# A linear-attention and FFN sandwich on eight cores: transposed inputs, a folded first norm and fixed PSUM homes

## The chip, the cores and the metric

One Trainium2 chip, all eight cores; each core computes one of the eight batch elements with the same program and no traffic between cores. The metric is the device time of the slowest core in microseconds (us). The engines are PE (matrix multiplication), DVE (vector), ACT (scalar), POOL (GpSimd) and SP (which here only starts DMAs). A profile is of one execution, on its slowest core.

## What is computed

For each core x is 4096 x 1024, float32:

```
h   = layernorm(x)                         (no affine part)
q, k, v = split(h @ W_qkv)                 16 heads of 64
k   = layernorm of k over each head's 64
y   = chunked causal linear attention:  y_t = q_t S + tril(q k^T) v,  S += k^T v
x1  = x + layernorm(y @ W_o)
g   = layernorm(layernorm(x1), gamma, beta)
z   = qlinear(gelu(qlinear(g, w1, b1)), w2, b2)
out = x1 + layernorm(z)
qlinear: activations to 8-bit integers by their row's absolute maximum,
         weights to -1, 0, 1 by the mean of |w|
```

W_qkv is 1024 x 3072, W_o 1024 x 1024, w1 4096 x 1024, w2 1024 x 4096, all float32 in HBM.

## The kernel before

The work is tiled by 128 rows of x, T = 32 tiles, in two stages. Each engine has its own program, written out in order by hand, with semaphores between them; loops run with t the tile whose attention is done, u = t + 1 the tile that is projected and f = t + 2 the tile that is normed.

**Attention.** For tile f, DVE takes the statistics of x (`ln1`, lines 434 to 437), ACT the root, DVE the reciprocal (`ln1_r`), ACT writes h1 in bfloat16 (`h1`, L722), and SP turns it with a transposing DMA (L914) into h1f, the stationary operand of the projections (`proj`, L282: K and Q whole, V in two halves; 16 matmuls of 512 columns each). ACT copies K and Q out of PSUM (L749, L765), SP turns both with transposing DMAs (L909, L927), PE makes the scores (L293), DVE masks them (L472), PE adds state and scores times v (L308, L316), updates the state (L325) and projects with W_o (L340). k's norm is a square on ACT (L757), a sum (L480), a root and a factor on v (L489). `x1` (L454) adds the normed result to x in place, `ln3` takes the next statistics (L461). SP stores x1 to HBM (L903), waits for that store, and loads the next x into the same of four buffers (L921). PSUM consists of three pairs of banks (PP), handed out in turn by number (nK, nQ, nV, nSC, nY, nWO, nF), with one semaphore s_fr a pair, and PZ for the state.

**Weights beside it.** w1 and w2 are read twice, in 32 pieces of 128 x 1024 each, a sum of |w| (on ACT, L792) first, then a quantisation: POOL writes lt = (w < -th) (L1006, two buffers), DVE (w > th) - lt (L500) into one of four small buffers, SP turns that with a transposing DMA (L933, L937) into w1p or w2p. The DMAs of the pieces are POOL's (L1022, twelve buffers; four from the 97th piece on, when w2p takes the place of eight). `line`, `cost` and `share` spread the pieces over the tiles: six sums a tile at first, three or four quantisations at the end. DVE's quantisations stand at three places of a tile's program.

**Filling.** DVE centres W_k by head as its eight chunks land (L635 to L640), POOL loads W_q and W_v with conversion to bfloat16, ACT sums W_o's rows (L838), POOL subtracts the means (L995, 2.83 us each) and only then starts on the pieces.

**FFN.** x1 is read back tile by tile from tile 0. `front_a` and `front_b` norm and quantise; SP turns the result; `ffn1` (L364) fills four slabs of 1024 columns, ACT applies gelu (L800), DVE finds the maximum (L569) and quantises (L586, L591), SP turns it, `ffn2` (L376) runs 64 matmuls a tile, and DVE and ACT finish norm and sum. The first tile's `ffn1` is woven into the last attention tile.

Of the kernel before, what the change touches and what calls it, by code (L numbers as in the profile page):

```python
# [21 lines left out]
def build(NT=4096):  # L22
# [5 lines left out]
    x_h = nc.dram_tensor("x", [NT, D], F32, kind="ExternalInput").ap()  # L28
    wqkv_h = nc.dram_tensor("w_qkv", [D, 3 * D], F32, kind="ExternalInput").ap()
    wo_h = nc.dram_tensor("w_o", [D, D], F32, kind="ExternalInput").ap()  # L30
    w1_h = nc.dram_tensor("w1", [HID, D], F32, kind="ExternalInput").ap()
    b1_h = nc.dram_tensor("b1", [1, HID], F32, kind="ExternalInput").ap()
    w2_h = nc.dram_tensor("w2", [D, HID], F32, kind="ExternalInput").ap()
# [7 lines left out]

# [13 lines left out]
    O_H1T = O_X + 16384  # L55
    O_H1F = O_H1T + 2048
    O_KT = O_H1F + 4096
    O_KF = O_KT + 4096
    O_QF = O_KF + 4096
    O_QT = O_QF + 4096  # L60
    O_V = O_QT + 2048
# [5 lines left out]
    O_PC = O_JUNK + 1024  # L67
    O_LT = O_PC + 16384
    O_WQT = O_LT + 4096
    O_MASK = O_WQT + 4096  # L70
    O_ONES = O_MASK + 256
    O_B1R = O_ONES + 512
# [5 lines left out]
    w1p = at("w1p", O_W1, [4, HID], BF16)  # L78
    w1q = w1p.bitcast(FP8).rearrange("p b (n e) -> p b n e", e=2)
    w2p = at("w2p", O_W2, [16, D], BF16)  # L80
    w2q = w2p.bitcast(FP8).rearrange("p b (n e) -> p b n e", e=2)
    kst = at("kst", O_W1, [8, 1024], F32)
    wost = at("wost", O_W2, [8, 1024], F32)
    xs = at("xs", O_X, [4, 1024], F32)
    h1t = at("h1t", O_H1T, [1024], BF16)
    h1f = at("h1f", O_H1F, [2, 8, 128], BF16)
    kt = at("kt", O_KT, [2, 1024], BF16)
    kf = at("kf", O_KF, [2, 8, 128], BF16)
    qf = at("qf", O_QF, [2, 8, 128], BF16)
    qt = at("qt", O_QT, [1024], BF16)  # L90
# [3 lines left out]
    scT = at("scT", O_SC, [2, 8, 128], BF16)  # L94
    ksq = at("ksq", O_KSQ, [1024], F32)
    junk = at("junk", O_JUNK, [512], BF16)
    pc = at("pc", O_PC, [4, 1024], F32)
    pc2 = at("pc2", O_W2, [8, 1024], F32)
    lt = at("lt", O_LT, [2, 1024], BF16)
    wqtp = at("wqtp", O_WQT, [4, 512], BF16)  # L100
    wqt = wqtp.bitcast(FP8).rearrange("p i (n e) -> p i n e", e=2)
    mask = at("mask", O_MASK, [128], BF16)
    ones = at("ones", O_ONES, [128], F32)
    b1r = at("b1r", O_B1R, [1024], BF16)
    st = at("st", O_ST, [512], F32)
    iid = at("iid", O_KSQ, [128], I32)
    b1w = at("b1w", O_SC, [1024], F32)
    b1hi = at("b1hi", O_Y, [1024], BF16)
    b1lo = at("b1lo", O_SBD, [1024], BF16)
# [11 lines left out]
    xq1f = [at("xq1f0", O_WQT, [9, 128], BF16), at("xq1f1", O_H1F, [9, 128], BF16)]  # L121
# [10 lines left out]
    bn1, mv1, sd1, r1, nb1 = cols(12), cols(4), cols(2), cols(2), cols(2)  # L132
# [3 lines left out]
    kcm = cols(32)  # L136
# [25 lines left out]

    def nSC(t, g):
        return 3 + 7 * t + 2 + g

    def nY(t):
        return 3 + 7 * t + 5

    def nWO(t):
        return 3 + 7 * t + 6  # L170

    def nF(t, s):
        if t == 0:
# [13 lines left out]
    s_fr = [sem(f"pair_emptied{i}") for i in range(3)]  # L187

    def emptied(n, h=1):
        return 2 * (n // 3) + 1 + h  # L190

    def before(n, h=1):
        return 2 * (n // 3) - 1 + h

    s_xld = [sem(f"x_loaded{i}") for i in range(4)]
    s_xst = [sem(f"x1_stored{i}") for i in range(4)]
    s_ost = [sem(f"out_stored{i}") for i in range(4)]
    s_kld = [sem(f"wk_loaded{i}") for i in range(8)]
    s_old = [sem(f"wo_loaded{i}") for i in range(8)]
    s_qld, s_vld = sem("wq_loaded"), sem("wv_loaded")  # L200
    s_kc, s_osum, s_oc = sem("wk_centred"), sem("wo_summed"), sem("wo_centred")
    s_b1 = sem("b1_loaded")
    s_b1s = sem("b1_split")
    s_b1r = sem("b1_rows")
    s_cst, s_iota, s_S0 = sem("constants"), sem("iota"), sem("state_zero")
    s_bn1, s_sd1, s_r1, s_h1 = sem("ln1_stats"), sem("ln1_sd"), sem("ln1_r"), sem("h1")
    s_sd2, s_bn3, s_sd3 = sem("ln2_sd"), sem("ln3_stats"), sem("ln3_sd")
    s_ksq, s_ksr, s_ksd = sem("k_squares"), sem("k_sums"), sem("k_sd")
    s_h1tp = [sem(f"h1_transposed{i}") for i in range(2)]
    s_ktp = [sem(f"k_transposed{i}") for i in range(2)]  # L210
    s_qtp = [sem(f"q_transposed{i}") for i in range(2)]
    s_K, s_Q, s_V = sem("pe_k"), sem("pe_q"), sem("pe_v")
    s_sc, s_Y, s_upd, s_wo = sem("pe_scores"), sem("pe_y"), sem("pe_state"), sem("pe_wo")
    s_S = sem("state_out")
    s_wld = [sem(f"piece_loaded{i}") for i in range(12)]
    s_abs, s_lt, s_q = sem("piece_summed"), sem("piece_lt"), sem("piece_quantized")
    s_wtp = [sem(f"piece_transposed{i}") for i in range(4)]
# [4 lines left out]
    s_f1, s_f2 = sem("pe_ffn1"), sem("pe_ffn2")  # L222
# [6 lines left out]
    gap = 12  # L229
    line = [("sum", 0, j) for j in range(NWP)] + [("sum", 1, j) for j in range(gap)]  # L230
    for j in range(NWP - gap):
        line += [("sum", 1, gap + j), ("quant", 0, j)]
    line += [("quant", 0, j) for j in range(NWP - gap, NWP)]
    line += [("quant", 1, j) for j in range(NWP)]
    cost = {"sum": 1.0, "quant": 1.75}
    share = sum(cost[p[0]] for p in line) / (T - 2)
    plan = [[] for _ in range(T)]
    spent = 0.0
    for p in line:
        plan[min(int(spent / share), T - 3)].append(p)  # L240
        spent += cost[p[0]]
# [5 lines left out]
    nsum = [sum(1 for p in pieces[:q] if p[0] == "sum") for q in range(len(pieces))]  # L247
    nqua = [sum(1 for p in pieces[:q] if p[0] == "quant") for q in range(len(pieces))]
# [14 lines left out]
    def piece_src(p):  # L263
        j = p[2]
        if p[1] == 0:
            return w1_h[j * 128:(j + 1) * 128, :]
        return (w2_h[(j // 4) * 128:(j // 4 + 1) * 128, :]
                .rearrange("p (e b n) -> p e b n", e=2, b=4)[:, :, j % 4, :])
# [4 lines left out]
    def pe_program(PE):  # L273
        def proj(u, n, c0, sem_done, halves=(0, 1)):
            hf = h1f[:, u % 2]
            for h in halves:
                if before(n, h) > 0:
                    PE.wait_ge(s_fr[n % 3], before(n, h))
                for kk in range(8):
                    if u == 0 and c0 == 1024 and h == 0:  # L280
                        PE.wait_ge(s_kc, kk + 1)
                    mi = PE.matmul(half(n, h), lhsT=hf[:, kk, :],  # L282
                                   rhs=wqkv[:, kk, c0 + h * 512:c0 + (h + 1) * 512],
                                   start=(kk == 0), stop=(kk == 7))
                mi.then_inc(sem_done, 1)
# [96 lines left out]
        for i in range(-1, T):  # L382
# [37 lines left out]
            if t >= 0:  # L420
                out_proj(t)
# [635 lines left out]
```

## Time and profile before

| | us |
|---|---|
| three runs | 1645.88, 1654.95, 1665.46 |
| median | 1654.95 |
| profiled execution: span of its slowest core | 1659.4 |
| the other cores' spans | 1617.2 to 1650.0 |
| PE, DVE, ACT, POOL busy in the span | 1463.2, 1100.9, 637.7, 295.3 |

The profiled execution's own time is not given apart from its span. A matmul's busy time is modelled, so a busy PE is not PE at its peak; idle time of an engine that bounds nothing costs nothing. "PEclk" is the granted TensorE clock as a share of its upper level. The DMA share counts the time of packets against 16 engines, and packets of several queues overlap, so it can exceed 1.

### The profile page before, as it was taken

The page shows a single profiled execution, that of the slowest core. Times are in us where ns is not written, and L with a number is a line of the kernel's source. Part 1 is how long each engine was busy: PE and PEld are TensorE (multiplying, and loading weights), DVE is VectorE, ACT ScalarE, POOL GpSimd, SP SyncE. Part 2 cuts the span into 40 slices and gives each one's busy share as a digit, 9 for nine tenths or more (in the row PEclk, how much of TensorE's full clock was granted, in tenths as well). Part 3 has the DMA queues.
Part 4 walks back from the last instruction along what each step waited for, and adds up shares of the span by engine and source line. Part 5 has one row for each costly group of instructions (what it writes and reads, how often), then busy time and mean ns, then how long its engine had stood idle before and what let it go on. Part 6 is the DMA issues. An engine that isn't in the chain of part 4 may idle for free.

```text
span 1659.4 us, 24788 instructions; the slowest of 8 cores (1617.2 to 1659.4 us)
## 1 busy us (share of the span) xinstructions
PE 1463.2 (88%) x8180; PEld 666.0 (40%) x8180; DVE 1100.9 (66%) x1836; ACT 637.7 (38%) x1009; POOL 295.3 (18%) x218
## 2 busy tenths in 40 slices
PE   0566878748999988879999999999999999999997
PEld 0232434324544444333444444444444444444443
DVE  6222536525788877557877777676768777777764
ACT  0445866525755544332323232323223232323231
POOL 1251105333566766200000000000000000000000
PEclk9877989878999999989999999999999999999999
DMA  9778999999999999923342524343343434253332
GB/s 216 178 200 241 251 190 209 192 153 224 237 236 234 240 212 173 190 59 84 76 99 59 116 59 102 72 96 80 80 94 78 97 60 114 58 107 68 89 73 64
DMA packets 351581, 226.61 MB, mean 137 GB/s; under 512 B 314200, under 2 KB 314200, under 8 KB 351456
## 3 DMA queue, kind: packets, MB, share of 16 engines
q1 hardware_dynamic: 329360, 147.95, 46.1%
q0 software_dynamic: 22096, 77.08, 18.1%
q8 instruction: 68, 1.11, 0.3%
q14 instruction: 57, 0.47, 0.1%
HBM read 119.03 MB, written 33.55 MB: 92 GB/s over the span
## 4 chain that ended last, share of the span: by engine, by line
PE 68%; DMA 15%; ACT 4%; SPq 3%; issue 3%; DVE 3%; DVEq 2%; POOL 2%; ACTq 1%; POOLq 0%
PE pz L376 27%; PE pp L364 27%; PE pp L282 10%; DMA h1f<-h1t 6%; DMA xs<-x 3%; DMA x1s<-xs 3%; PE pp L340 2%; PE pp L355 1%; SPq L909 1%; DMA qf<-qt 1%; ACT pc L792 1%; DVEq L443 1%; SPq L937 1%; DMA pc<-w 1%; POOL wo L995 1%
## 5 line engine op out<-in xcount | busy, mean ns | idle before, releaser
L282 PE MATMUL pp<-wqkv,h1f 128*128 128x512 bf16 x1536 | 372.8, 399 | 140.8 <-DMA h1f<-h1t 117.0
L364 PE MATMUL pp<-w1p,xq1f 128*128 128x512 fp8e4 x2048 | 459.3, 383 | 0.0
L376 PE MATMUL pz<-w2p,xq2f 128*128 128x512 fp8e4 x2048 | 447.1, 379 | 0.0
L376 PEld LDWEIGHTS pz<-w2p,xq2f 128*128 128x128 bf16 x2048 | 200.4, 98 | 241.6
L364 PEld LDWEIGHTS pp<-w1p,xq1f 128*128 128x128 bf16 x2048 | 196.4, 99 | 245.8 <-issue 23.0
L282 PEld LDWEIGHTS pp<-wqkv,h1f 128*128 128x128 bf16 x1536 | 150.4, 102 | 332.9 <-issue 179.5
L569 DVE TENSOR_REDUCE st<-gsb 128x1 f32<-128x1024 f32 x128 | 152.5, 1213 | 130.6 <-ACT gsb L800 130.2
L806 ACT ACT_TABLE_LOAD x31 | 39.8, 1283 | 469.5 <-DVE st L608 469.5
L1006 POOL TENSOR_SCALAR lt<-pc,st 128x1024 bf16<-128x1024 f32 x64 | 182.9, 2857 | 191.4 <-DVE wqtp L500 118.9
L800 ACT ACTIVATE gsb<-pp,st 128x1024 f32<-128x1024 f32 x128 | 142.2, 1111 | 106.2 <-PE pp L364 100.3
L340 PE MATMUL pp<-wo,yf 128*128 128x512 bf16 x512 | 118.2, 385 | 14.4 <-ACT yf L777 14.4
L1022 POOL DMA_DIRECT2D pc<-w x128 | 83.0, 649 | 136.9 <-ACT pc L792 92.5
L472 DVE TENSOR_TENSOR scT<-pp,mask 128x1024 bf16<-128x1024 f32 x64 | 75.3, 1218 | 43.2 <-PE pp L293 43.2
L591 DVE TENSOR_SCALAR xq2t<-gsb 128x1024 bf16<-128x1024 f32 x128 | 88.8, 694 | 19.0 <-issue 1.0
L500 DVE SCALAR_TENSOR_TENSOR wqtp<-pc,st,lt 128x1024 fp8e4<-128x1024 f32 x64 | 88.1, 1377 | 14.5 <-POOL lt L1006 6.0
L586 DVE TENSOR_SCALAR gsb<-gsb,st 128x1024 f32<-128x1024 f32 x128 | 95.7, 748 | 2.5
L434 DVE BATCH_NORM_STATS2 st<-xs 128x6 f32<-128x512 f32 x32 | 22.0, 689 | 113.1 <-DMA xs<-x 113.0
L340 PEld LDWEIGHTS pp<-wo,yf 128*128 128x128 bf16 x512 | 50.6, 99 | 76.3 <-issue 18.2
L601 DVE SCALAR_TENSOR_TENSOR zb<-pz,st,b2b 128x512 f32<-128x512 f32 x64 | 47.8, 747 | 42.2 <-PE pz L376 42.2
L792 ACT ACTIVATE pc<-pc 128x1024 f32<-128x1024 f32 x64 | 67.2, 1051 | 20.1 <-DMA pc<-w 19.6
L777 ACT CAST yf<-pp 128x512 bf16<-128x512 f32 x64 | 34.4, 588 | 79.7 <-PE pp L316 79.7
L715 ACT ACTIVATE st<-st 128x1 f32<-128x1 f32 x32 | 9.3, 290 | 136.7 <-DVE st L437 136.7
(98 smaller groups left out, 1181.6 us busy)
## 6 DMA issues: line engine op xcount, KB each, us to landing
pc<-w POOLq DMA_DIRECT2D x128, 512.0 KB, 8.9
xs<-x SPq DMA_DIRECT2D x32, 512.0 KB, 5.7
x1s<-xs SPq DMA_DIRECT2D x32, 512.0 KB, 6.4
xs<-x1s SPq DMA_DIRECT2D x32, 512.0 KB, 3.8
out<-xs SPq DMA_DIRECT2D x32, 512.0 KB, 3.0
kst<-w_qkv SPq DMA_DIRECT2D x8, 512.0 KB, 18.4
wqkv<-w_qkv POOLq DMA_DIRECT2D x2, 2048.0 KB, 38.7
wost<-w_o POOLq DMA_DIRECT2D x8, 512.0 KB, 19.2
```

Of the source, the lines that this page charges most:

```text
L282: mi = PE.matmul(half(n, h), lhsT=hf[:, kk, :], rhs=wqkv[:, kk, c0 + h * 512:c0 + (h + 1) * 512], start=(kk == 0), stop=(kk == 7))
L340: mi = PE.matmul(half(n, h), lhsT=yf[:, kk, :], rhs=wo[:, kk, h * 512:(h + 1) * 512], start=(kk == 0), stop=(kk == 7))
L364: mi = PE.matmul(half(n, h), lhsT=xf[:, kk, :], rhs=w1q[:, kk % 4, c0:c0 + 512, kk // 4], start=False, stop=(kk == 7), skip_group_check=True)
L376: mi = PE.matmul(PZ[:, h * 512:(h + 1) * 512], lhsT=xq2f[:, t % 2, kk, :], rhs=w2q[:, kk % 16, h * 512:(h + 1) * 512, kk // 16], start=(kk ...
L500: V.scalar_tensor_tensor(out=wqt[:, j % 4].rearrange("p n e -> p e n"), in0=piece_buf(q)[0].rearrange("p (e n) -> p e n", e=2), scalar=c1( ...
L569: V.tensor_reduce(out=c1(amq, s), in_=gsb[:, s * 1024:(s + 1) * 1024], axis=AX.X, op=ALU.max, apply_absolute_value=True)
L586: V.tensor_scalar(out=g, in0=g, scalar1=s2, scalar2=M32, op0=ALU.mult, op1=ALU.add)
L591: V.tensor_scalar(out=xq2t[:, s * 1024:(s + 1) * 1024], in0=g, scalar1=M32, scalar2=None, op0=ALU.subtract).then_inc(s_xq2, 1)
L792: A.activation(out=buf, in_=buf, func=AF.Abs, accum_out=c1((acc1, acc2)[p[1]], p[2])).then_inc(s_abs, 1)
L800: A.activation(out=gsb[:, s * 1024:(s + 1) * 1024], in_=pair(n)[:], func=AF.Gelu, scale=c1(dq1, t % 2)).then_inc(s_fr[n % 3], 2)
L1006: GP.tensor_scalar(out=lt[:, j % 2], in0=buf, scalar1=c1(nth, p[1]), scalar2=None, op0=ALU.is_lt).then_inc(s_lt, 1)
L1022: GP.dma_start(out=dst, in_=piece_src(p)).then_inc(s_ld, 16)
```

## The change

The host also lays x out transposed in blocks (xt) and gives w1 and w2 transposed. The first norm is not computed as h1 any more: the mean is taken out of W_qkv (each column less its mean over the input dimension, made with a matmul against 1/1024), so that PE projects x itself in bfloat16, loaded by POOL with conversion. The row's factor drops out where a norm follows: k's and the output's norm get other terms (ka, kb, oa) for their epsilon. Four DMA transposes a tile and those of the weights go; k is turned by PE with an identity, Q is projected turned, for two tiles at once. Each product has its own PSUM home: PA scores and y, PB K, Q and V in turn, PC the output projection, PZ turned k and the state. A third of the first 48 sums goes to DVE. The FFN takes tiles 28 to 31 first, whose x1 still lies in SBUF, then 0 to 27. The core of the diff ("..." for what is left out):

```diff
-    O_H1T = O_X + 16384
+    O_XT = O_X + 16384
...
-    w1q = w1p.bitcast(FP8).rearrange("p b (n e) -> p b n e", e=2)
+    w1q = at("w1q", O_W1, [8, HID], FP8)
+    w2q = at("w2q", O_W2, [32, D], FP8)
...
+    PA, PB, PC = PP
+    def order(j):
+        return (j + T - 4) % T
+    def fpair(n):
+        return PP[(1, 2, 1)[n] if n < 3 else n % 3]
...
+    lead = 16
+    alone = [("sum", 0, j) for j in range(NWP)] + [("sum", 1, j) for j in range(lead)]
...
+    first, end = 1, T - 2
+    per_sum = 1 / 5.6
+    per_quant = (end - first - len(alone) * per_sum) / (2 * NWP)
...
+    on_dve = {p for a, p in enumerate(alone) if a % 3 == 2}
...
+        def proj_q(p, part, h):
...
+            for b in range(2):
+                j = 4 * part + 2 * h + b
+                for kk in range(8):
+                    mi = PE.matmul(PB[:, h * 512 + b * 256:h * 512 + b * 256 + 256
+                                      ].rearrange("p (a n) -> p a n", a=2),
+                                   lhsT=wqkv[:, kk, j * 128:(j + 1) * 128],
+                                   rhs=xt[:, s0:s0 + 2, kk, :],
...
+        def turn_k(u):
+            PE.wait_ge(s_ko, 2 * u + 2)
...
+            for j in range(8):
+                mi = PE.transpose(PKT[:, j * 128:(j + 1) * 128],
+                                  kt[:, u % 2, j * 128:(j + 1) * 128], ident[:])
...
         for i in range(-1, T):
             t, u = i, i + 1
+            p, part = (i + 2) // 2, i % 2
+            if t >= 0:
+                scores(t, 0)
             if u < T:
-                PE.wait_ge(s_h1tp[u % 2], 16 * (u // 2 + 1))
-                proj(u, nK(u), 1024, s_K)
+                proj_k(u)
...
+            if t >= 0:
+                scores(t, 1)
...
+                    proj_q(p, part, 0)
+                turn_k(u)
+                if 2 * p < T:
+                    proj_q(p, part, 1)
...
             if t >= 0:
                 attend(t)
                 if t < T - 1:
                     state(t)
             if u < T:
-                proj(u, nV(u), 2048, s_V, (1,))
+                proj_v(u)
...
     def dve_program(V):
+        def k_ready(kk):
+            V.wait_ge(s_cm, 8)
+            V.tensor_tensor(out=wqkv[:, kk, 1024:2048], in0=stg1[:, kk], in1=PC[:],
+                            op=ALU.subtract).then_inc(s_kc, 1)
...
         for i in range(-1, T + 1):
             t, u, f = i, i + 1, i + 2
+            if 0 <= t < T:
+                masked(t, 0)
+            if t >= 1:
+                x1(t - 1)
...
+            if t >= 1:
+                ln3(t - 1)
...
+            if 0 <= t < T:
+                masked(t, 1)
+            if u < T:
+                k_sums(u)
...
+            for p in plan[t] if 0 <= t < T else []:
+                if p[0] == "quant":
+                    quant_piece(p)
+                elif p in on_dve:
+                    piece_sum(p)
+            if f < T:
+                ln1(f)
+            if u < T:
+                v_scaled(u)
...
     def sp_program(SP):
...
+            if 1 <= t <= T - 4:
+                n = t + 3
+                SP.wait_ge(s_x1, 2 * t)
+                SP.dma_start(out=rows(x1_h, t - 1), in_=xs[:, (t - 1) % 4]
+                             ).then_inc(s_xst[(t - 1) % 4], 16)
+                SP.wait_ge(s_xst[n % 4], 16 * (n // 4))
+                SP.wait_ge(s_bn3, t)
+                SP.dma_start(out=xs[:, n % 4], in_=rows(x_h, n)).then_inc(s_xld[n % 4], 16)
...
     def pool_program(GP):
+        def xt_load(n):
+            if n >= 4:
+                GP.wait_ge(s_V, 2 * (n - 4) + 2)
+            GP.dma_start(out=xt[:, n % 4], in_=xt_h[n * 128:(n + 1) * 128, :].rearrange(
+                "p (k n) -> p k n", k=8)).then_inc(s_xtl[n % 4], 16)
```

In the filling, SP loads the 1024 columns of K, then Q into two float32 staging areas (`stg1`, `stg2`), V and W_o behind them into the same places as `k_ready` and `q_ready` free them. DVE centres K by head, ACT casts each chunk (`w_cast`), PE forms the column means from the casts (`col_mean`), DVE subtracts them (`k_ready`, `q_ready`, `v_ready`, 24 in all) and adds W_o's row means (`o_ready`, four before and four after the first tile's second mask; half of the sums on ACT fall inside that tile). The plan of the pieces comes to 5 or 6 sums in each of tiles 1 to 8, 3 quantisations and up to 2 sums in each of tiles 9 to 16 (2 quantisations in tile 9, 4 in tile 14), and 3 quantisations in each of tiles 17 to 29 (4 in tile 22); tile 19 is the first with only four buffers.

## Rows read from the trace of the kernel before

**Rows 1.** Busy time by stretch; the first line names the columns.

```profile
core 5: us, PE busy (x) PEld busy (x) DVE busy (x) ACT busy (x) POOL busy (x), PEclk, DMA share, GB/s
0.00:108.70 108.70, 34.31 (x167) 14.95 (x168) 39.80 (x58) 28.34 (x48) 37.32 (x38) 0.87 0.78 180
108.70:710.90 602.20, 504.04 (x3606) 244.45 (x3604) 374.71 (x579) 331.65 (x691) 258.01 (x180) 0.92 1.07 215
710.90:767.80 56.90, 42.45 (x201) 17.45 (x202) 36.16 (x68) 18.73 (x25) 0.00 (x0) 0.85 0.25 66
767.80:1659.40 891.60, 882.45 (x4209) 389.14 (x4206) 650.19 (x1133) 258.95 (x246) 0.00 (x0) 1.00 0.37 83
```

**Rows 2.** Timeline of PE where the parts change: start us, us, line.

```profile
103.05 6.07 PE L340 MATMUL pp<-wo,yf 128*128 128x512 bf16 x16 [13.24 <-ACT yf L777]
...
707.25 3.62 PE L340 MATMUL pp<-wo,yf 128*128 128x512 bf16 x16
...
767.66 4.70 PE L376 MATMUL pz<-w2p,xq2f 128*128 128x512 fp8e4 x21
```

**Rows 3.** Busy time by stretch, columns as in rows 1.

```profile
405.12:420.96 15.84, 15.84 (x121) 7.82 (x120) 12.12 (x19) 11.17 (x24) 6.95 (x7) 1.00 1.09 274
...
567.78:583.46 15.68, 15.68 (x121) 7.76 (x120) 14.01 (x20) 8.92 (x20) 10.77 (x6) 1.00 1.13 240
108.70:143.20 34.50, 16.33 (x123) 7.92 (x122) 8.34 (x14) 18.94 (x41) 4.75 (x9) 0.84 1.03 321
143.20:235.00 91.80, 78.04 (x529) 37.48 (x530) 44.44 (x81) 65.28 (x133) 15.35 (x24) 0.91 0.99 228
```

**Rows 4.** Waits of DVE, PE, 108.7 to 710.9: us, times, longest.

```profile
DVE st L434 <- DMA xs<-x: 110.7, 15, 24.2
...
PE pp L282 <- DMA h1f<-h1t: 65.8, 8, 20.7
```

**Rows 5.** Chain of waits, 300 to 400 us: start, us, what.

```profile
328.89 20.35 DMA x1s<-xs
349.36 16.52 DMA xs<-x
```

**Rows 6.** Groups by line and shape: busy us, mean ns, idle before.

```profile
L1006 POOL TENSOR_SCALAR lt<-pc,st 128x1024 bf16<-128x1024 f32 x64 | 182.9, 2857 | 191.4 <-DVE wqtp L500 118.9 <-DMA pc<-w 34.0 <-DVEq L523 33.4
L569 DVE TENSOR_REDUCE st<-gsb 128x1 f32<-128x1024 f32 x128 | 152.5, 1213 | 130.6 <-ACT gsb L800 130.2 <-issue 0.4
...
L500 DVE SCALAR_TENSOR_TENSOR wqtp<-pc,st,lt 128x1024 fp8e4<-128x1024 f32 x64 | 88.1, 1377 | 14.5 <-POOL lt L1006 6.0 <-DMA w2p<-wqtp 4.8 <-DMA w1p<-wqtp 2.2
L1022 POOL DMA_DIRECT2D pc<-w x128 | 83.0, 649 | 136.9 <-ACT pc L792 92.5 <-DVE wqtp L500 39.9 <-issue 3.7
...
L792 ACT ACTIVATE pc<-pc 128x1024 f32<-128x1024 f32 x64 | 67.2, 1051 | 20.1 <-DMA pc<-w 19.6
...
L454 DVE SCALAR_TENSOR_TENSOR xs<-pp,st,xs 128x512 f32<-128x512 f32 x64 | 45.1, 746 | 2.7 <-issue 0.4
...
L722 ACT ACTIVATE h1t<-xs,st 128x1024 bf16<-128x1024 f32 x32 | 39.7, 1241 | 12.2 <-DVE st L444 12.1
...
L489 DVE TENSOR_TENSOR vt<-pp,st 128x1024 bf16<-128x1024 f32 x32 | 39.2, 1225 | 16.5 <-PE pp L282 16.2
...
L777 ACT CAST yf<-pp 128x512 bf16<-128x512 f32 x64 | 34.4, 588 | 79.7 <-PE pp L316 79.7
...
L308 PE MATMUL pp<-qf,sbd 128*128 128x128 bf16 x256 | 21.7, 233 | 5.8 <-DVE scT L472 5.8
```

**Rows 7.** Timeline of DVE during filling, the last chunk of W_k.

```profile
34.02 1.22 DVE L635 TENSOR_REDUCE st<-kst 128x16 f32<-128x1024 f32 x1 [0.29 <-DMA kst<-w_qkv]
...
35.57 1.23 DVE L640 TENSOR_TENSOR wqkv<-kst,st 128x1024 bf16<-128x1024 f32 x1
```

**Rows 8.** Timeline of POOL and of DVE near 549 us.

```profile
547.13 2.85 POOL L1006 TENSOR_SCALAR lt<-pc,st 128x1024 bf16<-128x1024 f32 x1
...
549.14 1.27 DVE L500 SCALAR_TENSOR_TENSOR wqtp<-pc,st,lt 128x1024 fp8e4<-128x1024 f32 x1
```

More of the change, by code:

```diff
@@ L226, in build @@
                                             sem("ln5_r"), sem("zn"), sem("out_ready"))
[L229 to L236, printed above, removed]
-    plan = [[] for _ in range(T)]
[L238 to L241, printed above, removed]
+    lead = 16
+    alone = [("sum", 0, j) for j in range(NWP)] + [("sum", 1, j) for j in range(lead)]
+    mixed = []
+    for j in range(0, NWP - lead, 2):
+        b = 3 * j // 2
+        mixed += [("sum", 1, lead + j), ("quant", 0, b), ("quant", 0, b + 1),
+                  ("sum", 1, lead + j + 1), ("quant", 0, b + 2)]
+    mixed += [("quant", 0, j) for j in range(3 * (NWP - lead) // 2, NWP)]
+    mixed += [("quant", 1, j) for j in range(NWP)]
+    first, end = 1, T - 2
+    per_sum = 1 / 5.6
+    per_quant = (end - first - len(alone) * per_sum) / (2 * NWP)
+    plan = [[] for _ in range(T)]
+    spent = float(first)
+    for p in alone:
+        plan[int(spent)].append(p)
+        spent += per_sum
+    for p in mixed:
+        plan[min(int(spent), end - 1)].append(p)
+        spent += per_quant if p[0] == "quant" else 0.0
     last_sum = [max(i for i in range(T) if ("sum", k, NWP - 1) in plan[i]) for k in range(2)]
@@ L815, in act_program @@
         A.wait_ge(s_cst, 1)
-        ln1_sd(0)
-        h1(0)
+        for g in range(4):
+            A.dma_start(out=b1w[32 * g:32 * g + 1].rearrange("p (c n) -> p c n", c=2),
+                        in_=b1_h.rearrange("o (c g n) -> o c g n", c=2, g=4)[:, :, g, :]
+                        ).then_inc(s_b1, 16)
+        for g in range(16):
+            w_cast(g)
         for i in range(-1, T):
-            t, u, f = i, i + 1, i + 2
+            t, u = i, i + 1
+            p, part = (i + 2) // 2, i % 2
+            now = [w for w in plan[t] if w[0] == "sum" and w not in on_dve] if t >= 0 else []
             if t >= 1:
                 ln2_sd(t - 1)
-            if f < T:
-                ln1_sd(f)
+            for w in now[:1]:
+                piece_sum(w)
             if u < T:
                 k_out(u)
+                k_square(u)
             else:
                 gelu(0, 0)
-            if f < T:
-                h1(f)
-            if u < T:
-                k_square(u)
             if t >= 1:
@@ new lines, in sp_program @@
+        for kk in range(8):
+            SP.wait_ge(s_kc, kk + 1)
+            SP.dma_start(out=stg1[:, kk], in_=chunk(kk, 2048)).then_inc(s_st1[kk], 16)
+        for kk in range(8):
+            SP.wait_ge(s_qc, kk + 1)
+            SP.dma_start(out=stg2[:, kk], in_=rows(wo_h, kk)).then_inc(s_st2[kk], 16)
+        for n in (2, 3):
+            SP.dma_start(out=xs[:, n], in_=rows(x_h, n)).then_inc(s_xld[n], 16)
+        for t in range(T):
+            if 1 <= t <= T - 4:
+                n = t + 3
+                SP.wait_ge(s_x1, 2 * t)
@@ L963, in sp_program @@
                 SP.wait_ge(s_out, t)
[L964 removed]
+                SP.dma_start(out=rows(out_h, order(t - 1)), in_=xs[:, (t - 1) % 4]
                              ).then_inc(s_ost[(t - 1) % 4], 16)
```

759 lines of the change are left out of this document (385 added, 374 removed).

## The prediction

> **What bounds the kernel now.** I read the table of busy time by stretch first, cut where the trace itself changes its work. The cuts are PE's end of the first output projection (its 16 matmuls from 103.05 take 6.07; I cut at 108.7 us), its end of the 31st (707.25 + 3.62 = 710.9 us), and the first w2 matmul of the FFN (767.66; I cut at 767.8 us) [rows 2]. So there are four parts: filling, 108.7 us; thirty attention tiles, 602.2 us; the hand-over, 56.9 us; and the FFN, 891.6 us [rows 1]. The reader should see two things there. In the FFN part PE is busy for 882.45 of 891.6 us at a granted clock of 1.00, that is its upper level of 2.4 GHz: nothing that the other engines save can shorten it. In the attention part PE is busy for 504.0 of 602.2 us, DVE for 374.7, ACT for 331.7, at a clock of 0.92: there no engine is the limit on the average. A tile takes 602.2 / 30 = 20.07 us.
>
> Next the same view for single tiles: the one from 405.12 to 420.96 takes 15.84 us with PE busy throughout, and the one from 567.78 takes 15.68 us [rows 3]. So the work needs some 15.85 us a tile, and 4.2 us a tile, 127 us in all, are stalls and the low clock that follows them. The list of waits names them: PE waited 65.8 us for the transposing DMA of h1, and DVE 110.7 us for x [rows 4]. The chain of waits shows how they hang together: the store of x1 took 20.35 us and the load of the next x into the same buffer 16.52 us, one after the other, before the norm, h1, its transposition and the projections could begin [rows 5]. Both belong to a DMA system that is never free: its share is 1.07 of sixteen engines in the attention part at 215 GB/s [rows 1], though it moved 321 GB/s in the stretch from 108.7 [rows 3]. I put the difference down to the transposing transfers, of which the slow stretches hold most; no row here separates them.
>
> **The change, part by part.** The FFN's loop, its PSUM rotation (apart from the first four slabs) and its DMAs keep their number and order of work; w1q and w2q are read from another layout by matmuls of the same shape. I cost that at nothing: 891.6 us stays.
>
> *Attention tiles, PE.* The projections keep their columns. Q now goes as 32 matmuls of 256 columns a tile in place of 16 of 512. Sixteen of 512 take 3.62 us [rows 2], so the bounds are 0 (time goes by columns) and +3.6 us (as dear as 512 each); I take 0, since the eight 128-column matmuls of L308 take 21.7 / 256 x 8 = 0.68 us [rows 6], which is time by columns and not by count. Turning k adds eight such matmuls: +0.68; from below nothing, from above eight at 3.62 / 16 = 1.8 us. Scores and Q are cut in two, three more breaks that I estimate at 0.1 us each. PE needs 15.85 + 0.68 + 0.3 = 16.8 us a tile.
>
> *DVE.* A tile with three quantised pieces has 14.01 us of DVE work (the tile from 567.78 in [rows 3]). The change removes the reciprocal and one small operation of the first norm and adds three small ones with two drains, about +0.4; two half scalings of v for one whole, +0.1: 14.5 us. But the three quantisations of a tile, which stood apart, now stand one behind the other, and GpSimd prepares them through two lt buffers. The third comparison starts only when the first quantisation is done and, in the last eleven quantising tiles, behind a piece's issue (0.65 us): 0.65 + 2.86 = 3.5 us, while the second quantisation fills 1.38 of it [rows 6]. DVE stands for 2.1 us, with hand-overs by semaphore, which I estimate at 0.2 us each, some 2.7: 17.2 to 17.3 us a tile there. Queued behind it on DVE are the next norm and the scaling of v, for which PE's next K waits. With twelve buffers the issue falls away: 1.5 us, 16.3, under PE's 16.8; I take 17.0 for those ten tiles. By the new plan two tiles (14 and 22) have four pieces: +3.5 each.
>
> *ACT.* The tile from 405.12 with two sums has 11.17 us [rows 3]. h1 goes (L722, 1.24) and the copy of turned k comes (two of 0.59 from L777, 1.2); four sums at 1.05 and an estimated 0.2 for reading the result, instead of two, add 2.5: 13.6 us, under 16.8. One sum in three of the first 48 goes to DVE, at 1.21 (L569) [rows 6]: two a tile in tiles without quantisation, 14.5 - 4.1 + 2.4 = 12.8 us. Covered.
>
> *GpSimd and the queues.* Three comparisons and issues are 10.5 us a tile, the xt load's issue about 1: covered by 17. SP loses all transposes of the attention part (h1, k, q and 64 of the weights). Bytes a tile in the first part: 5.6 pieces, x and x1 of 0.52 MB, xt of 0.26 written, 4.25 MB; in 16.8 us 253 GB/s, under the 321 seen [rows 3] but above the 228 of the stretch from 143.2. I take it as hidden; the lower rate is a rival. A converting load of xt alone is not in the trace: from below it costs nothing (it is issued three tiles ahead), from above, if it came as late as the 20.35 us store, still nothing, as three tiles are 50 us.
>
> *The x ring.* Store and load of x stay in series on SP. x1 is done about 0.4 + 1.2 + 1.7 us (a score half; one mask, as large as L489's product; L454 twice with its reciprocal [rows 6]) into a tile, and the norm that wants the next x now stands last on DVE, some 13 us into the next tile instead of at its head. So store plus load have 16.8 + 13 - 3.5 = 26 us before anything waits; without transposes I expect half of that.
>
> Sum of the attention part: 8 tiles x 16.8 + 10 x 17.0 + 11 x 17.3 + two extra pieces 7 + the last tile 16.8 = 134 + 170 + 190 + 7 + 17 = 518 us, for 602.2 before.
>
> *Filling.* DVE centres a chunk of W_k in 34.02 to 36.80, 2.78 us [rows 7]. Eight chunks and the b1 split: first chunk at about 7 us, done at 31. The last cast and column mean: 33. Then 24 subtractions with PSUM of 1.23 us each (as L489 [rows 6]): K until 43, the norm 45, Q until 55, sums of k, V until 66.5. PE has Q done meanwhile; V, its scaling and the first tile, inside which the four last row sums of W_o on ACT (1.25 each by the same) and their additions on DVE fall, bring the first output projection to an end at about 91 us, for 108.7. The loads behind it are four blocks of weights of 4.2 MB, four xt and two x tiles of 0.52 MB, 20 MB; at 321 GB/s they end at 62 us, at 180 GB/s, the mean of the old filling [rows 1], at 111. I take 91 and keep 85 to 115.
>
> *Hand-over.* The FFN's first norm still follows the last scaling of v; only the scores of the last tile come earlier, and the FFN's first four tiles wait for no reload of x1. 56.9 becomes about 50; between 42 and 57.
>
> Total: 91 + 518 + 50 + 891.6 = 1551 us for the span of 1659.4. That span is of one profiled execution, 4.4 us above the median of the runs shown, 1654.95; I take 4 off: **1547 us**.
>
> **A rule weighed.** Row first: the quantisation that began at 549.14 took 1.27 us although GpSimd's comparison ran from 547.13 to 549.98 [rows 8]. The Trainium skill ("SBUF — State Buffer", "Who interferes with whom") says that a DVE instruction with two SBUF inputs and a GpSimd one that reads SBUF hold a port pair exclusively, the other blocking. By it each third comparison would wait for the second quantisation, up to 1.38 - 0.65 = 0.7 us in 21 tiles, and the sum would be up to 1562; I give that 0.1, inside the forecast's chance. These rows do not bear the rule out: by it the quantisation would have waited until 549.98.
>
> **The rivals.** (1) *DMA becomes the bound of tiles 1 to 16.* At 228 GB/s [rows 3] 4.25 MB take 18.6 us, +1.7 a tile: 1574. For it: the share is already above 1. Against: 321 GB/s were moved before, and the transposing transfers go. (2) *Single homes expose hand-overs.* One pair now serves K, Q and V in turn, each half handed over three times a tile through ACT or DVE; if each PE wait cost 0.4 us at five places, +2 us a tile: 1547 + 31 x 2 = 1609. Against: between two uses of a half lie at least 1.8 us of PE work and a copy takes 0.59 [rows 6]. (3) *The stalls stay under another name.* x still goes store, then load; if the waits of DVE for x, 110.7 us [rows 4], stayed and only filling and hand-over gained, 1655 - 25 = 1630 to 1650. (4) *Slower: the x ring sets the pace.* If store and load took 20.35 + 16.52 = 36.9 us [rows 5] throughout tiles 1 to 18, a tile would last 36.9 + 3.5 - 13 = 27.4 us: + 18 x 10.4, 1735. It decides from 32.5 us on, where the time is the old one. For it: bursts of six pieces share the DMA engines with x. Against: without transposes the stretch from 108.7 was fast.
>
> **How the numbers follow.** The forecast has 0.64 (its own range 1515 to 1585: filling 85 to 115, a tile 16.5 to 17.6), rival 1 0.12, rival 2 0.11, rival 3 0.07, rival 4 0.06. What a measurement tells from no change is about 1%, 16.5 us. Faster by more than that hold the forecast and rivals 1 and 2, 0.87; rival 3 is mostly within it, with the milder ring 0.06; slower 0.07. The range 1510 to 1620 leaves out rivals 3 and 4 and small tails.
>
> **What would show it.** Right: the FFN part again some 892 us; attention tiles of 16.7 to 17.5 us with PE busy above 95% at a clock near 1.00; no DVE wait for x; a wait of DVE for lt once a tile, 2 to 3 us in the last eleven; the end of the first output projection near 91 us. Wrong: PE waits for q, k or v copies in every tile (rival 2), DMA share high with ACT waiting for pieces (rival 1), DVE's norm waiting for x (rivals 3 and 4), or a filling beyond 115 us because the weights come late.

## The result and the profile after

The kernel after takes **1555.9 us** (median; 1555.5 to 1556.0 in three executions), the one before on the same chip 1660.2: a ratio of **0.939, 95% interval 0.933 to 0.945**. I had predicted 1547, in 1510 to 1620. Ranges of times are of executions in which no die's granted clock was lower than the other's, and the traces shown are of cores of such a die.

The profiled execution has a span of 1554.5 us, 104.9 less than before. The first view is busy time by stretch, cut, to within 0.2 us, at the same places as [rows 1]: the end of the first output projection, of the 31st, the first w2 matmul. Columns after the length: busy time (instructions) of PE, its weight loads, DVE, ACT, POOL; clock, DMA share, GB/s.

```profile
0.00:89.40 89.40, 55.27 (x296) 23.52 (x296) 71.06 (x94) 47.80 (x64) 16.97 (x38) 0.94 0.89 263
89.40:610.40 521.00, 499.72 (x4293) 292.78 (x4292) 397.83 (x657) 317.44 (x634) 272.37 (x211) 0.99 0.65 197
610.40:662.85 52.45, 42.10 (x202) 17.38 (x202) 35.98 (x68) 18.72 (x25) 0.00 (x0) 0.84 0.18 32
662.85:1554.50 891.65, 882.42 (x4208) 389.18 (x4206) 650.45 (x1133) 258.85 (x246) 0.00 (x0) 1.00 0.37 83
```

Against [rows 1]: filling 108.7 to 89.4, attention 602.2 to 521.0, hand-over 56.9 to 52.5, FFN unchanged. In the attention part PE is busy as long as before (499.7 and 504.0); what went is its idle time, and with it the low clock: 0.92 to 0.99. The DMA share fell from 1.07 to 0.65.

Next the list of waits of the kernel after: who waited for whom, us in total, times, longest.

```profile
DVE scT L565 <- PE pp L333: 40.9, 13, 6.4
...
DVE w2q L601 <- POOL lt L1080: 32.8, 12, 2.9
...
DVE w1q L601 <- POOL lt L1080: 28.5, 10, 3.2
...
PE pp L267 <- DVE vt L582: 19.6, 19, 4.3
```

[Rows 4] had 110.7 us of DVE waiting for x and 65.8 of PE waiting for h1; neither is there any more. DVE's wait for GpSimd's comparison (lt) has grown from 6.0 us [rows 6] to 61.3, 22 times about 2.8. The timelines show how it reaches PE; first DVE's and then POOL's, in tile 14, one of the two with four quantizations of weight pieces (start, us, engine, line, what, [idle before <- releaser]):

```profile
324.30 1.28 DVE L601 SCALAR_TENSOR_TENSOR w1q<-pc,st,lt 128x1024 fp8e4<-128x1024 f32 x1 [2.81 <-POOL lt L1080]
...
327.95 1.29 DVE L582 TENSOR_TENSOR vt<-pp,st 128x512 bf16<-128x512 f32 x2
```

```profile
316.38 3.73 POOL L1080 TENSOR_SCALAR lt<-pc,st 128x1024 bf16<-128x1024 f32 x1 [3.31 <-DVE w1q L601]
320.06 0.58 POOL L1113 DMA_DIRECT2D pc<-w2t  x1
320.64 0.53 POOL L1113 DMA_DIRECT2D pc<-w1t  x1
321.20 3.00 POOL L1080 TENSOR_SCALAR lt<-pc,st 128x1024 bf16<-128x1024 f32 x1
```

The third comparison waits for the first quantization, which frees its buffer; the fourth follows the third and two issues. Behind the fourth quantization stand the norm and the scaling of v, and PE waits for that. Rows of PE and the window of its second matmul group give the price:

```profile
324.10 0.40 PE L333 MATMUL pp<-qf,kf 64*128 64x128 bf16 x8
328.79 6.26 PE L267 MATMUL pp<-wqkv,xt 128*128 128x512 bf16 x16 [4.29 <-DVE vt L582]
...
335.31 1.92 PE L286 MATMUL pp<-xt,wqkv 128*128 128x256 bf16 x16
...
340.62 3.63 PE L316 MATMUL pp<-wqkv,xt 128*128 128x512 bf16 x16
```

```profile
328.79:334.98 6.19, 6.19 (x16) 2.07 (x18) 4.56 (x8) 0.59 (x1) 5.44 (x6) 0.56 0.81 256
```

After 4.29 us without work the next sixteen matmuls ran at a granted clock of 0.56, near the lower level of 0.5, and took 6.26 us; sixteen of the same shape take 3.63 where no gap stands before them, as at 340.62. 16.55 + 4.29 + 2.63 make the 23.5 us that this tile lasts.

### The profile page after: what moved, and what is told of

It reads as the page before. It is cut to its first block, busy times and chain, and to the rows that moved or that the text cites. A ratio compares the mean times of both kernels' runs of the same rounds, so it can differ in the third digit from the quotient of the medians.

```text
span 1554.5 us, 26152 instructions; the slowest of 8 cores (1546.2 to 1554.5 us)
## 1 busy us (share of the span) xinstructions
PE 1479.5 (95%) x8996; PEld 722.9 (47%) x8996; DVE 1155.3 (74%) x1950; ACT 642.8 (41%) x969; POOL 289.3 (19%) x248
## 3 DMA queue, kind: packets, MB, share of 16 engines
q0 software_dynamic: 23984, 77.11, 17.7%
## 4 chain that ended last, share of the span: by engine, by line
PE 77%; DVE 5%; issue 5%; DVEq 4%; DMA 3%; POOL 3%; ACT 2%; ACTq 0%; POOLq 0%; SPq 0%
PE pp L421 29%; PE pz L433 28%; PE pp L267 6%; PE pp L316 4%; PE pp L286 3%; PE pp L381 3%; POOL lt L1080 3%; DMA pc<-w1t 3%; DVEq L530 2%; PE pp L412 1%; DVE w2q L601 1%; ACT cbf L828 1%; DVEq L497 1%; DVE vt L582 1%; DVE scT L565 1%
## 5 line engine op out<-in xcount | busy, mean ns | idle before, releaser
L421 PE MATMUL pp<-w1q,xq1f 128*128 128x512 fp8e4 x2048 | 458.8, 382 | 0.0
L433 PE MATMUL pz<-w2q,xq2f 128*128 128x512 fp8e4 x2048 | 447.1, 379 | 0.0
L433 PEld LDWEIGHTS pz<-w2q,xq2f 128*128 128x128 bf16 x2048 | 200.4, 98 | 241.6
L421 PEld LDWEIGHTS pp<-w1q,xq1f 128*128 128x128 bf16 x2048 | 196.3, 98 | 245.5 <-issue 22.3
L267 PE MATMUL pp<-wqkv,xt 128*128 128x512 bf16 x512 | 121.1, 391 | 19.7 <-DVE vt L582 19.6
L286 PE MATMUL pp<-xt,wqkv 128*128 128x256 bf16 x1024 | 122.7, 273 | 0.0
L316 PE MATMUL pp<-wqkv,xt 128*128 128x512 bf16 x512 | 117.9, 384 | 2.1 <-ACT qf L874 2.0
L286 PEld LDWEIGHTS pp<-xt,wqkv 128*128 128x128 bf16 x1024 | 96.7, 98 | 14.1 <-issue 0.6
L267 PEld LDWEIGHTS pp<-wqkv,xt 128*128 128x128 bf16 x512 | 49.0, 100 | 81.0 <-issue 29.7
L316 PEld LDWEIGHTS pp<-wqkv,xt 128*128 128x128 bf16 x512 | 48.0, 99 | 57.7 <-issue 4.8
L860 ACT CAST kt<-pp 128x512 bf16<-128x512 f32 x64 | 37.5, 586 | 81.9 <-PE pp L267 81.3
L601 DVE SCALAR_TENSOR_TENSOR w2q<-pc,st,lt 128x1024 fp8e4<-128x1024 f32 x32 | 45.6, 1450 | 32.8 <-POOL lt L1080 32.8
```

The source lines that it names most:

```text
L267: mi = PE.matmul(hb(PB, h), lhsT=xt[:, u % 4, kk, :], rhs=wqkv[:, kk, 1024 + h * 512:1536 + h * 512], start=(kk == 0), stop=(kk == 7))
L286: mi = PE.matmul(PB[:, h * 512 + b * 256:h * 512 + b * 256 + 256].rearrange("p (a n) -> p a n", a=2), lhsT=wqkv[:, kk, j * 128:(j + 1) * 128],
L316: mi = PE.matmul(hb(PB, h), lhsT=xt[:, u % 4, kk, :], rhs=wqkv[:, kk, 2048 + h * 512:2560 + h * 512], start=(kk == 0), stop=(kk == 7))
L421: mi = PE.matmul(hb(ps, h), lhsT=xf[:, kk, :], rhs=w1q[:, kk, c0:c0 + 512], start=False, stop=(kk == 7), skip_group_check=True)
L433: mi = PE.matmul(PZ[:, h * 512:(h + 1) * 512], lhsT=xq2f[:, t % 2, kk, :], rhs=w2q[:, kk, h * 512:(h + 1) * 512], start=(kk == 0), stop=(k ...
```

## The experiments

**What is left above PE's own time.** On the kernel after, DVE's order alone:

```diff
+            now = plan[t] if 0 <= t < T else []
+            qs = [p for p in now if p[0] == "quant"]
             if 0 <= t < T:
                 masked(t, 0)
...
+            for p in qs[:1]:
+                quant_piece(p)
             if 0 <= t < T:
                 masked(t, 1)
...
-            for p in plan[t] if 0 <= t < T else []:
-                if p[0] == "quant":
-                    quant_piece(p)
-                elif p in on_dve:
+            for p in now:
+                if p in on_dve:
                     piece_sum(p)
+            for p in qs[1:2]:
+                quant_piece(p)
             if f < T:
                 ln1(f)
+            for p in qs[2:]:
+                quant_piece(p)
             if u < T:
                 v_scaled(u)
```

> Edit: of each tile's weight quantizations on VectorE the first stands ahead of the second masked copy, the second behind the third norm's reciprocal, the rest behind the first norm of the tile after next; their order is unchanged. Theory (what is left above TensorE's own 16.55 us a tile is VectorE waiting for the third GpSimd compare, late because the quantizations stand in one bunch and the compares have two buffers): the waits of 2.8 to 2.9 us for that compare go, the two tiles with four quantizations fall from 23.4 to at most 19 us, the tiles with three from 16.8 to 18.3 to about 16.6; the attention part loses 12 to 22 us, the time is 1534 to 1545. Rival (TensorE's own hand-overs and the transfers set these tiles): within 4 us of the kernel after.

It took 1526.9 to 1529.6 us, ratio to before 0.916 (0.912 to 0.920), 27 below the kernel after: more than I expected. No wait of DVE for lt is left among the longer ones, and of thirty tiles 27 take 16.54 to 16.66 us. Of the others two take 16.8 and 17.7, the latter one of those with four quantizations (the other takes 16.54), and the last 14.7. The attention stretch, its columns as above:

```profile
87.50:583.67 496.17, 493.56 (x4295) 291.53 (x4296) 392.47 (x657) 315.01 (x634) 262.09 (x211) 1.00 0.72 207
```

PE is busy 493.6 of 496.2 us at clock 1.00. So in the kernel after DVE's bunch cost 25 us and almost nothing else stood above PE: for the fixed PSUM homes and all other hand-overs together 2.6 us of idle PE are left.

> The spread alone once more, beside the run above on the same chip: 1526 to 1531 expected, since the chips differ by less than 0.3% so far; another time would say that the difference of the two versions is the chip's.

1528.4 to 1530.2 (ratio 0.911, 0.906 to 0.917), so the time repeats. ("The run above" in that text is the last one on k below, beside which this one ran.)

**Where the old stalls came from.** The kernel before sent h1, k and q of each tile through transposing transfers (turns, for short; three a tile, not four as the section on the change has it) on SyncE's queue, and the quantized weights as well. I put three turns a tile back into tiles 1 to 8, the "sum tiles", which take sums of |w| but quantize nothing, of unchanging data that nobody needs:

```diff
             if 1 <= t <= T - 4:
                 n = t + 3
+                if t <= 8:
+                    if t == 1:
+                        SP.wait_ge(s_vc, 8)
+                    for r in range(3):
+                        SP.dma_start_transpose(out=trash[:, r], in_=wqkv[:, t - 1, 2048:3072]
+                                               ).then_inc(s_tr[r], 16)
                 SP.wait_ge(s_x1, 2 * t)
```

> Edit: in each of tiles 1 to 8 the queue of SyncE issues three more transposing transfers of 128x1024 bf16, into memory that is not in use, with nobody waiting for them before the first quantization; the result is the same. Theory (the gain of the change lies in the transposing transfers taken off the DMA path): in the kernel before, the SyncE queue's packets took 46.1% of 16 engines' 1649 us and in the one after 30.7% of 1554 us, a difference of 283 us or 8.8 us of all engines for each of 32 tiles; in the sum tiles the DMA engines are 0.86 busy of 16.55 us, so 14.2 and 8.8 make 23 us a tile: the eight tiles rise to between 18.5 and 23 us, the time by 15 to 52 us. Rival (the new order of loads and norms alone made the gain, the queues have room): sum tiles stay at 16.6, the time within 4 us of the kernel after.

1580.7 to 1598.2 us: 25 to 42 more, inside the range, but not in the way I wrote (where the span is also misquoted: 1659 and not 1649 us, which makes 9.0 us a tile and not 8.8). Most sum tiles still took 16.55 us; on the two cores that I followed, cores 4 and 5, one and two of them grew by 6 to 12 us. The queue shows why. These are DVE's end of x1, the timeline of SyncE's queue (its issues; "SPq") and DVE's norm, all on core 4.

```profile
173.80 1.41 DVE L549 SCALAR_TENSOR_TENSOR xs<-pp,st,xs 128x512 f32<-128x512 f32 x2
...
178.71 8.59 SPq L1031 DMA_TRANSPOSE trash<-wqkv  x3
187.40 0.60 SPq L1034 DMA_DIRECT2D x1s<-xs  x1
203.00 0.33 SPq L1038 DMA_DIRECT2D xs<-x  x1
203.38 14.12 SPq L1031 DMA_TRANSPOSE trash<-wqkv  x3
...
207.20 0.69 DVE L530 BATCH_NORM_STATS2 st<-xs 128x6 f32<-128x512 f32 x1 [7.88 <-DMA xs<-x]
```

The issuing of three turns held the queue for 8.6 and 14.1 us. x1 was ready at 175.21, but its store stood behind the turns and was issued only at 187.40; the next load waits for that store, which landed just before 203.00. In the kernel after the same queue holds only these two, of 0.33 us each, and the store is issued 0.1 us after x1 in every tile; in the kernel before a single turn held the queue for 12.78 us:

```profile
143.28 0.33 SPq L1023 DMA_DIRECT2D x1s<-xs  x1
153.17 0.33 SPq L1027 DMA_DIRECT2D xs<-x  x1
```

```profile
120.56 12.78 SPq L914 DMA_TRANSPOSE h1f<-h1t  x1
```

The Trainium skill ("Perfetto Trace Analysis", "DMA Instruction — HWDGE (DVE, Sync)") says that such a row spans the wait for the descriptor generator and the generating, not the moving of data. The rows agree in that the issue of a plain load or store mostly takes 0.33 us, where the transfer itself lands after 3.0 to 4.4 us (medians of the kernel after); that a turn's is so long is measured here.

The held issue is only one of two ways in which a turn delays what stands behind it. In the kernel before, the store was issued 0.1 us after x1 in every tile but one of the last, and x came late all the same. The rows around the longest wait, DVE's x1 and the queue:

```profile
327.40 1.41 DVE L454 SCALAR_TENSOR_TENSOR xs<-pp,st,xs 128x512 f32<-128x512 f32 x2
...
319.47 7.01 SPq L933 DMA_TRANSPOSE w1p<-wqtp  x3
328.89 2.69 SPq L903 DMA_DIRECT2D x1s<-xs  x1
331.74 11.81 SPq L909 DMA_TRANSPOSE kf<-kt  x1
343.70 4.74 SPq L914 DMA_TRANSPOSE h1f<-h1t  x1
349.36 0.33 SPq L921 DMA_DIRECT2D xs<-x  x1
```

The store landed 20.35 us after its issue and the load 16.52 after its own [rows 5]; the last of the three turns ahead of the store landed at 344.87, the store at 349.24, the turns of k and h1 at 357.0 and 362.2, the load at 365.89. In this trace all 216 transfers of the queue between 80 and 720 us landed in the order of their issue, and so did those of the kernel after and of the runs with turns. So, as far as these traces go, a transfer behind turns lands after them, also where its own issue was not held; how much of that is the order and how much the busy DMA engines, no run parts.

To part the turns from their bytes, the same three transfers as plain copies:

```diff
-                        SP.dma_start_transpose(out=trash[:, r], in_=wqkv[:, t - 1, 2048:3072]
-                                               ).then_inc(s_tr[r], 16)
+                        SP.dma_start(out=trash[:, r].rearrange("p k n -> p (k n)"),
+                                     in_=wqkv[:, t - 1, 2048:3072]).then_inc(s_tr[r], 16)
```

> Edit: as in the run with three more turns in each of tiles 1 to 8, but the three transfers of 128x1024 bf16 are plain copies of the same bytes to the same memory, on the same queue at the same place. In the run with turns SyncE's queue stood 7.8 to 14.1 us a tile in its three transposing issues, and one x came 7.9 us late for it. Theory (it is the transposing issue that blocks the queue behind which x is stored and loaded): a plain issue takes 0.33 us, x is stored as in the kernel after, no stall in the sum tiles, the time within 4 us of the kernel after (1555.9). Rival (the added bytes, 0.8 MB a tile beside 4.25, are what delays x): stalls as with the turns, the cores at 1560 to 1595.

1551.6 to 1553.7 us, and no sum tile above 17.6; the queue's row:

```profile
186.96 2.79 SPq L1031 DMA_DIRECT2D trash<-wqkv  x3
```

The bytes cost no time; it is the turning. But they are not free: on the core of the page the way from x1 to the landing of the next x took up to 22.4 us in the sum tiles, against 15.0 in the kernel after and 32.0 and 35.8 with the turns (cores 4 and 5). DVE's waits for x began in the run with turns at some 23 us, so the copies stayed just under what the norm's late place allows.

The other half of the change is where the norm of x stands:

```diff
         for i in range(-1, T + 1):
             t, u, f = i, i + 1, i + 2
+            if f < T:
+                ln1(f)
             if 0 <= t < T:
                 masked(t, 0)
...
-            if f < T:
-                ln1(f)
             if u < T:
                 v_scaled(u)
```

> Edit: the statistics of x for the tile after next are taken at the head of VectorE's iteration, as in the kernel before, instead of at its end. Theory (transfers got short since the turns went): x is stored and loaded in 4.4 and 4.1 us (medians of the kernel after), under the 13 us that the head leaves, so VectorE waits for no x and the time is within 5 us of the kernel after. Rival (the later place of the norm is what took the waits for x away): waits for xs of 5 to 10 us a tile in the sum tiles, the time up by over 15 us.

1556.2 to 1560.5 us: the theory's time, but not its reason, as DVE did wait for x:

```profile
DVE st L528 <- DMA xs<-x: 25.2, 7, 10.6
```

One tile took 27.0 us for it. The time held because the move also keeps the norm from standing behind the third quantization: mixed tiles (9 to 18: mostly three quantizations, with twelve buffers) fall from 17 to 16.55. The distance from x1 to the norm that wants the next x is 9 to 11 us in this order, not 13.

> Edit: both of the two edits above together. Theory (turns in the queue are what makes x late, the place of the norm decides who waits for it): the sum tiles as in the run with the turns alone, plus waits of VectorE for xs which that run has not; the time 5 to 30 us above that run. Rival (independent): the sum of the two separate differences.

1593.2 to 1599.9 us. By time it is hardly above the turns alone, whose slowest core varies, and the rival's sum fits it too; the median of the eight cores, 1581 to 1587 against 1571 to 1576, speaks for the theory. The waits of DVE for x doubled against the 25.2 us:

```profile
DVE st L530 <- DMA xs<-x: 54.7, 6, 22.1
```

Then both, with the turns in sixteen tiles instead of eight:

> Edit: the statistics of x at the head of VectorE's iteration, as before, and three more turns on SyncE's queue in each of tiles 1 to 16, instead of 1 to 8. Theory (whatever stands in the queue behind turns is late in every tile in which pieces of the weights are loaded as well): the 38 us that eight such tiles cost grow to 60 to 80, the time is 1615 to 1635. Rival (only the sum tiles, whose DMA engines are 0.86 busy, stretch the turns): the time is that of the run with eight tiles, 1593 to 1602.

1633.3 to 1635.5 us, as the theory had it; on its slowest core eight of the first sixteen tiles take 24 to 34 us. Its wait for x is near that of [rows 4], 110.7:

```profile
DVE st L530 <- DMA xs<-x: 89.0, 13, 18.5
```

As in the kernel before it is the landing that is late here and not the issue: in 14 of the 16 tiles the store was issued 0.1 us after x1, and it landed up to 19.0 us later. So three idle turns a tile and the old place of the norm bring back 78 us, about the 81 that the attention part had gained. That the size agrees so well is in part chance: PE does not wait for these turns, as it did for h1, and tiles 17 to 30 have none of them.

**k on TensorE or by DMA.** The turn on PE and ScalarE's copy out taken back:

```diff
-                turn_k(u)
...
-                kf_out(u)
...
+        def k_turn(u):
+            SP.wait_ge(s_ko, 2 * u + 2)
+            if u >= 1:
+                SP.wait_ge(s_sc, 2 * u)
+            SP.dma_start_transpose(out=kf[:], in_=kt[:, u % 2]).then_inc(s_kf, 16)
...
+            if t + 1 < T:
+                k_turn(t + 1)
```

> Edit: k is turned by one transposing transfer a tile on SyncE's queue again, ahead of the store of x1; the eight transposes on TensorE and the copy out on ScalarE go. Theory (a turn in the queue costs more than the 0.45 us that TensorE spends): in the sum tiles the issue takes 2.6 to 4.7 us (a third of the three turns' 7.8 to 14.1) and x or kf come late now and then, in the other tiles VectorE's wait for the compares stays; the time is 0 to 20 us above the kernel after. Rival (one turn a tile is hidden, TensorE's time counts): 0.45 us off each of 31 tiles, 6 to 14 us below.

1563.9 to 1564.9 us, 8 to 9 above: the theory's. Tiles that nothing disturbs take 16.10, 0.45 less, and others more than give it back. With the spread quantizations:

> Edit: the spread quantizations and k turned by DMA together. With the spread alone each tile takes TensorE's 16.54 us. Theory (the turn is late in the loaded tiles, hidden in the others): tiles of 16.1 us from the tenth on, stalls of a few us in some of the first eight; the time within 10 us of the spread alone (1528.5). Rival (hidden everywhere): 16.1 in all tiles, 10 to 14 us below the spread alone.

1522.4 to 1525.2 us (ratio 0.912, 0.907 to 0.918), within 10 us of the spread alone, as the theory had it; another chip was used, so the few us between the two tell nothing. Nearly all tiles take 16.10 us, also the loaded ones; but the first output projection comes at 87.2 us instead of 83.9 to 85.1, and one tile, where PE waited for kf, took 21.6:

```profile
143.00 0.40 PE L319 MATMUL pp<-qf,kf 64*128 64x128 bf16 x8 [3.76 <-DMA kf<-kt]
```

So I left the first nine tiles to PE:

> Edit: quantizations spread as in the run with the spread alone; k is turned on TensorE for tiles 0 to 8 and by DMA from tile 9 on. Theory (the turn by DMA is late only in the filling and in the loaded tiles): the first output projection is back near 84 us (87.2 with all turns by DMA), nine tiles of 16.54 and the others of 16.10, no stall: 23 x 0.44 = 10 us below the spread alone, 1517 to 1520. Rival (a turn in the queue makes some tile late anywhere): 1522 to 1528, as with all turns by DMA.

1527.1 to 1532.1 us, no better than the spread beside it on the same chip: the rival, and a little above its 1522 to 1528. Which tile is hit differs from core to core: one has no tile over 16.6, the slowest three in a row of 18.6, 21.8 and 20.9 us, and the slowest of eight sets the time. The turn on PE costs 0.45 us in every tile, and no tile waited for it.

**The FFN's first tiles.** The order undone; x1 of the last four tiles is stored too, and the first four loaded in their place:

```diff
     def order(j):
-        return (j + T - 4) % T
+        return j
...
-                SP.dma_start(out=xs[:, n % 4], in_=rows(x_h, n)).then_inc(s_xld[n % 4], 16)
+                SP.dma_start(out=xs[:, n % 4], in_=rows(x_h, n) if n < T else rows(x1_h, n - T)
+                             ).then_inc(s_xld[n % 4], 16)
```

> Edit: the FFN takes the tiles from the first on, as in the kernel before; the last four x1 tiles are stored too and the first four loaded into their places during the last three tiles. Theory (the prediction's step: the FFN's first tiles wait for no reload of x1): the hand-over grows from 52.5 by 2 to 5 us. Rival (store and load take 4.4 and 3.5 us and are hidden behind a tile of 16.5): the time within 2 us of the kernel after.

One execution, 1557.1 us; the hand-over, cut in the same way, is 52.38 us (52.45 before the edit):

```profile
611.54:663.92 52.38, 42.02 (x201) 17.39 (x202) 36.03 (x67) 18.72 (x25) 0.00 (x0) 0.84 0.27 72
```

The rival: the reload was hidden, and the order is worth nothing that this one execution shows.

## Why the prediction was right

It was right in its sum and in most of its terms: filling 91, measured 89.4; attention 518, 521.0; hand-over 50, 52.5; FFN 891.6, 891.65. The sum fits better than its terms: a shorter PE tile and a last tile of 15.2 us make up for the two tiles with four quantizations. The 4 us taken off the span had no ground: the execution with the span of 1554.5 took 1556.0.

- *PE's tile.* I had 16.8 us, measured 16.55. Q in 256 columns costs 0, as I took it: two groups of sixteen take 1.92 and 1.91 us against 3.63 for sixteen of 512. Turning k costs 0.45, not 0.68. No row stood behind the 0.1 us for each of three breaks; without the turn a tile takes 16.10, so the breaks and all else new come to 0.25.
- *DVE's bunch.* Nine mixed tiles average 16.99 us (17.0 predicted), nine late ones (from 19 on, with four buffers) 17.37 (17.3). No row stood behind the 0.2 us of a hand-over either; DVE's wait is 2.8 us, for the 2.7 that it went into. The mechanism, the third comparison through two buffers, is the measured one, and the spread removes it. In the mixed tiles, though, I had DVE at 16.3 under PE's 16.8; it was DVE that took the 17.
- *The four-quantization tiles.* This is the mis-sized term: +3.5 each, measured 23.5 and 23.3 us, 6.2 above the means of their two groups. I had counted the comparison and the quantization, but not what the gap does to PE: the next sixteen matmuls at the low clock, 2.6 us more.
- *The transposes.* I put the stalls down to the transposing transfers and said that no row separated them. Runs have now: with plain copies nothing, with turns 25 to 42 us, with the norm's old place as well and 16 tiles 78. What I had not seen is the path. I argued with the DMA engines' share; it is the queue, in which a store and a load stand behind turns: in the run with turns alone mainly behind their issue, in the kernel before mainly by the order of landing. Why the turns themselves take 10 to 25 us to land there stays open. I also took the stretch from 108.7, with its 321 GB/s, for one without transposes; it holds the issue of 12.78 us and a load that landed 10.7 us after its own issue.
- *The x ring.* I had a distance of 26 us and half of it used, and no wait for x appeared: store and load took 11.5 to 15.0 us in the sum tiles, and waits began at some 23. With the norm at the head, where 9 to 11 us are left, seven came, 25.2 us in all, and the time stayed within 5 us because other tiles gained: the later place is a reserve, which only the turns used up.
- *The hand-over.* Of the 7 us that I gave it, 4.5 came, and none from the FFN's order. What else shortened it, the earlier scores among them, was not tried alone.
- *Filling.* 19 us came, near the 17.7 predicted; no experiment divided it among its parts.
- *Rivals.* DMA as the bound of tiles 1 to 16 fell: with a DMA share of 0.86 the sum tiles run at PE's time, and 0.8 MB more a tile did not change the time. The single PSUM homes fell with the tiles of 16.54. The x ring becomes slow when the turns are there, but even with sixteen tiles of them the time, 1634, is not above the kernel before's.
- *The rule weighed.* I had said that [rows 8] don't bear it out; the rows of after do in part, and in a dozen tiles the third comparison is 0.87 us longer beside the second quantization. The section at the end has it.

## What to carry to other kernels

Look at the order in a DMA queue, not only at the DMA engines' share: a transposing transfer held it for 1.2 to 12.8 us, and what was issued behind it, here a store and the load into the same buffer, was issued later or landed later. Ask also how much lateness the consumer can bear: the norm's place made it some 10 or some 23 us here. Where work goes through two buffers between two engines, spread the consumer's part over its loop and do not bunch it: 25 us here, for an edit that only moves lines. Moving work that is never late onto the busiest engine can be right even where that engine sets the time, if the alternative is late now and then on one of eight cores.

## What the runs showed of the hardware

*A GpSimd comparison and a VectorE quantization exclude each other, but only for a part.* In the kernel after, POOL's and DVE's timelines:

```profile
246.46 2.46 DVE L601 SCALAR_TENSOR_TENSOR w1q<-pc,st,lt 128x1024 fp8e4<-128x1024 f32 x2
...
247.90 3.72 POOL L1080 TENSOR_SCALAR lt<-pc,st 128x1024 bf16<-128x1024 f32 x1 [6.71 <-DVE w1q L601]
```

With the spread:

```profile
292.71 2.83 POOL L1086 TENSOR_SCALAR lt<-pc,st 128x1024 bf16<-128x1024 f32 x1 [4.35 <-DVE w1q L601]
...
294.78 1.27 DVE L601 SCALAR_TENSOR_TENSOR w1q<-pc,st,lt 128x1024 fp8e4<-128x1024 f32 x1
...
296.65 2.85 POOL L1086 TENSOR_SCALAR lt<-pc,st 128x1024 bf16<-128x1024 f32 x1
...
298.37 1.28 DVE L601 SCALAR_TENSOR_TENSOR w1q<-pc,st,lt 128x1024 fp8e4<-128x1024 f32 x1
```

A comparison that begins 1.02 us before a running quantization ends (246.46 + 2.46 = 248.92) takes 3.72 instead of 2.85 us; of the kernel after's comparisons from 230 us on, the twelve that began with 1.01 to 1.03 left took 3.72 to 3.74, six with 0.3 left 3.00, and the 29 beside no quantization 2.83 to 2.87. The other way round, a quantization that begins 2.07 or 1.72 us into a running comparison takes its usual 1.27, and the comparison its usual time. In the kernel before, the seven that began 0.15 to 0.45 us into one took 2.06 to 1.76: all end 2.21 us after its start, so that they seem held for its first 0.94 us (2.21 - 1.27). The Trainium skill ("SBUF — State Buffer", "Who interferes with whom") says that a DVE instruction with two SBUF inputs contends with a GpSimd one that reads SBUF, and, of DVE's two-port mode, that whoever issues first has the shared pair for the whole instruction. The runs agree that two such instructions block each other; they show the comparison's hold to last about a third of its 2.85 us in the profile, whose spans on POOL are rough.
